# Strassen's seven block products in 14 of the 32 chunks of the first feed-forward stage

### What does this kernel compute?

```python
x = layernorm(x + attention(x))
h = silu(x @ w1.T * s1) * (x @ w2.T * s2)    # the stage that is changed: w1, w2 are 4096 x 1024
h = gelu(h @ h1.T * t1)                      # h1, h2 are 4096 x 4096
h = gelu(h @ h2.T * t2)
x = layernorm(x + h @ w3.T * s3)
```

### What does the change do?

In chunks 3, 5, ..., 29 of each pass the stage's two weight blocks and two halves of the rows are taken as a 2 x 2 block product with the 1024 inputs split into even and odd blocks of 128. Seven products of 4 matmuls each go into seven banks. VectorE forms the sums of the weights (`up_sums`, into `wadd[0]` and `wsub[0]`), once in a pass the sums and differences of the input (`x1_forms`, after the gate of chunk 0), and the combines (`up_combine`); ScalarE copies three products and takes the silu in two halves. The banks are given out in a ring of 8, there is one `s1t` in place of two, so that a silu waits for the gate before it, and `weight_sums` for the first hidden block stands ahead of VectorE's waits for chunk 31, not behind them. The host lays `wblk` out by blocks.

```diff
+UP7 = tuple(range(3, 30, 2))
...
+    def up_products(self, e, t, c):
+        s = self.s
+        raw = self.weights(("up", t, c)).rearrange("p (b k f) -> p b k f", b=4, k=4)
+        if c not in UP7:
...
+            return
+        e.wait_ge(s["usum"], 2 * seven_before(32 * t + c) + 2)
+        e.wait_ge(s["xform"], 8 * (t + 1))
+        for j in range(7):
+            self.wait_up_bank(e, t, c, j)
+            wk, wi = W_FORM[j]
+            wf = {"raw": raw, "add": self.wadd[0], "sub": self.wsub[0]}[wk]
+            ak, ai = A_FORM[j]
+            for k in range(4):
...
+                i = e.matmul(self.up_bank(c, j), wf[:, wi, k, :], x, start=(k == 0), stop=(k == 3))
+            i.then_inc(s["up_mm"], 1)
...
+    def up_sums(self, e, t, c):
...
+        e.tensor_add(out=self.wadd[0][:], in0=raw[:, 0:3], in1=raw[:, 1:4]).then_inc(s["usum"], 1)
+        e.tensor_sub(out=self.wsub[0][:], in0=raw[:, 0:2], in1=raw[:, 2:4]).then_inc(s["usum"], 1)
+
+    def x1_forms(self, e, t):
...
+        e.tensor_add(out=self.xadd[:, 0], in0=x12, in1=x11).then_inc(s["xform"], 1)
+        e.tensor_add(out=self.xadd[:, 1], in0=x11, in1=x22).then_inc(s["xform"], 1)
+        e.tensor_add(out=self.xadd[:, 2], in0=x22, in1=x21).then_inc(s["xform"], 1)
+        e.tensor_sub(out=self.xsub[:], in0=x12, in1=x22).then_inc(s["xform"], 1)
+        for k in range(4):
+            if k == 3 and t == 1:
+                e.wait_ge(s["store"], 16 * 8)
+            e.tensor_sub(out=self.xsub2[k], in0=x11[:, k], in1=x21[:, k]).then_inc(s["xform"], 1)
...
+    def up_combine(self, e, t, c):
...
+        e.wait_ge(s["ucopied"], 3 * f + 2)
+        e.wait_ge(s["gate"], gates(g))
+        e.tensor_add(out=tc[:], in0=tb[:], in1=ta[:]).then_inc(s["ucomb"], 1)
+        self.wait_up(e, g, M3)
+        e.wait_ge(s["ucomb"], 8 * f + 1)
+        e.tensor_add(out=ta[:], in0=self.up_bank(c, M3), in1=ta[:]).then_inc(s["ucomb"], 1)
...
+        self.wait_up(e, g, M6)
+        e.wait_ge(s["ucomb"], 8 * f + 7)
+        e.tensor_add(out=td[:], in0=td[:], in1=self.up_bank(c, M6)).then_inc(s["ucomb"], 1)
+        s2 = self.scl[:, 1, c:c + 1]
+        e.wait_ge(s["silu"], gates(g) + 2)
+        e.scalar_tensor_tensor(out=self.hid[:, 2 * (c % 2) + 1, c // 2, :], in0=tb[:], scalar=s2, in1=tc[:],
+                               op0=Alu.mult, op1=Alu.mult).then_inc(s["gate"], 1)
+        e.wait_ge(s["ucomb"], 8 * f + 8)
+        e.scalar_tensor_tensor(out=self.hid[:, 2 * (c % 2), c // 2, :], in0=td[:], scalar=s2, in1=ta[:],
+                               op0=Alu.mult, op1=Alu.mult).then_inc(s["gate"], 1)
...
+                if c == 31:
+
+                    e.wait_ge(s["up_mm"], up_count(32 * t + max(UP7) + 1))
+                    self.weight_sums(e, t, 0)
...
-                if c == 31:
-                    self.weight_sums(e, t, 0)
...
+                if c == 0:
+                    self.x1_forms(e, t)
+                    self.up_sums(e, t, min(UP7))
+                if c in UP7 and c + 2 in UP7:
+                    self.up_sums(e, t, c + 2)
```

More of the change, by code:

```diff
@@ L104, in piece_count, with seven_before, up_count, gates @@
     return 4 * sum(products(x) for x in range(r)) + (q + 1) * products(r)
+UP7 = tuple(range(3, 30, 2))
+def seven_before(g):
+    t, c = divmod(g, 32)
+    return t * len(UP7) + sum(1 for x in UP7 if x < c)
+def up_count(g):
+    return 2 * g + 5 * seven_before(g)
+def gates(g):
+    return g + seven_before(g)
+UP_BASE = [0]
+for _c in range(31):
+    UP_BASE.append(UP_BASE[-1] + (8 if _c in UP7 else 4))
+UP_BEFORE = {}
+_last = {}
+for _c in range(32):
+    for _j in range(7 if _c in UP7 else 4):
+        UP_BEFORE[_c, _j] = _last.get((UP_BASE[_c] + _j) % 8)
+    for _j in range(7 if _c in UP7 else 4):
+        _last[(UP_BASE[_c] + _j) % 8] = (_c, _j)
 SUB_AT = [max(2 * i + 1, 10 + i) if i < 15 else 31 for i in range(16)]
@@ L139, in __init__ @@
         self.d_wv = din("wv", [4, 128, 2, 1024])
-        self.d_up = din("wblk", [32, 128, 2, 8, 128])
+        self.d_up = din("wblk", [32, 128, 4, 4, 128])
         self.d_h = (din("h1t", [16, 4, 128, 4, 4, 128]), din("h2t", [16, 4, 128, 4, 4, 128]))
@@ L202, in __init__ @@
         self.tmp = [at(f"tmp{i}", TMP_O + 2 * i * KB1, [128, 512], F32) for i in range(3)]
-        self.s1t = [at(f"s1t{i}", TMP_O + 6 * KB1 - (8 - 4 * i) * KB1, [128, 1024], F32) for i in range(2)]
+        self.utmp = [at(f"utmp{i}", SUM_O + (8 + 2 * i) * KB1, [128, 512], F32) for i in range(4)]
+        self.s1t = at("s1t", SUM_O + 12 * KB1, [128, 1024], F32)
+        self.xadd = at("xadd", B_O + 16 * KB1, [128, 3, 4, 512], BF16)
+        self.xsub = at("xsub", B_O + 28 * KB1, [128, 4, 512], BF16)
+        self.xsub2 = [self.fadd[:, 0, 15, :], self.fadd[:, 1, 15, :], self.fadd[:, 2, 15, :], self.fsub[:, 0, 15, :]]
         self.s3 = at("s3", SUM_O, [128, 1024], F32)
@@ L209, in __init__ @@
             "xq_ld0 xq_ld1 f_t f_pt f_mm f_y f_bn f_mv f_lnv f_rstd f_nb f_x1 xt_mm xt_ev rows_st late x1_ld "
-            "up_mm silu gate fadd0 fsub0 fadd1 fsub1 wsum h_mm copied comb gelu dn_mm z_mul z_add z_bn z_mv z_lnv z_rstd z_nb z_last z_out store").split()
+            "up_mm ucopied ucomb usum xform silu gate fadd0 fsub0 fadd1 fsub1 wsum h_mm copied comb gelu dn_mm z_mul z_add z_bn z_mv z_lnv z_rstd z_nb z_last z_out store").split()
         self.s = {n: nc.alloc_semaphore(name=n) for n in names}
@@ L231, in piece @@
         if k == "up":
-            return self.d_up[x[2]].rearrange("p w a f -> p (w a f)")
+            return self.d_up[x[2]].rearrange("p b k f -> p (b k f)")
         if k == "h":
@@ L249, in wait_weight_used @@
         if x[0] == "up":
-            e.wait_ge(s["up_mm"], 2 * (32 * x[1] + x[2] + 1))
+            e.wait_ge(s["up_mm"], up_count(32 * x[1] + x[2] + 1))
         elif x[0] == "h":
@@ L332, in first_differences @@
         s = self.s
-        e.wait_ge(s["gate"], 32 * t + 2 * i + 2)
+        e.wait_ge(s["gate"], gates(32 * t + 2 * i + 2))
         if t == 0:
@@ L493, in tensor_program @@
                     e.wait_ge(s["z_mul"], 16)
[L494 to L504, removed]
+                self.up_products(e, t, c)
             for g in range(2):
@@ L535, in last_products, with up_bank, wait_up_bank @@
         return x
+    def up_bank(self, c, j):
+        b = (UP_BASE[c] + j) % 8
+        return self.ps[:, b * 512:(b + 1) * 512]
+    def wait_up_bank(self, e, t, c, j):
+        s = self.s
+        before = UP_BEFORE[c, j]
+        if before is None:
+            return
+        x, i = before
+        g = 32 * t + x
+        f = seven_before(g)
+        if x not in UP7:
+            e.wait_ge(s["silu" if i < 2 else "gate"], gates(g) + 1)
+            return
+        if i in (M5, M4, M3):
+            e.wait_ge(s["ucopied"], 3 * f + i + 1)
+        if i in (M3, M2, M1, M7, M6):
+            e.wait_ge(s["ucomb"], 8 * f + {M3: 2, M2: 6, M1: 7, M7: 5, M6: 8}[i])
+    def up_products(self, e, t, c):
+        s = self.s
+        raw = self.weights(("up", t, c)).rearrange("p (b k f) -> p b k f", b=4, k=4)
+        if c not in UP7:
+            for w in range(2):
+                for dd in range(8):
+                    for th in range(2):
+                        if dd == 0:
+                            self.wait_up_bank(e, t, c, 2 * w + th)
+                        i = e.matmul(self.up_bank(c, 2 * w + th), raw[:, (2, 0)[w] + dd % 2, dd // 2, :],
+                                     self.x1fm[:, dd, th * 512:(th + 1) * 512], start=(dd == 0), stop=(dd == 7))
+                i.then_inc(s["up_mm"], 1)
+            return
+        e.wait_ge(s["usum"], 2 * seven_before(32 * t + c) + 2)
[6 more added lines that the diff above has]
+            for k in range(4):
+                if ak == "raw":
+                    x = self.x1fm[:, 2 * k + (ai in (A21, A22)), (ai in (A11, A21)) * 512:(ai in (A11, A21)) * 512 + 512]
+                elif ak == "add":
+                    x = self.xadd[:, ai, k, :]
+                else:
+                    x = self.xsub[:, k, :] if ai == 0 else self.xsub2[k]
+                i = e.matmul(self.up_bank(c, j), wf[:, wi, k, :], x, start=(k == 0), stop=(k == 3))
+            i.then_inc(s["up_mm"], 1)
     def wait_bank(self, e, n):
@@ L570, in seven_products @@
         if i == 0 and g == 0:
-            e.wait_ge(s["gate"], 32 * t + 8 * q + 8)
+            e.wait_ge(s["gate"], gates(32 * t + 8 * q + 8))
             e.wait_ge(s["fadd0"], 16 * t + 4 * q + 4)
@@ L579, in seven_products @@
             if q == 0 and i == 0 and g == 0:
-                e.wait_ge(s["silu"], 32 * (t + 1) - (1 if n % 8 < 4 else 0))
-                e.wait_ge(s["gate"], 32 * (t + 1) - (1 if n % 8 < 4 else 0))
+                e.wait_ge(s["silu"], gates(32 * (t + 1) - (1 if n % 8 < 4 else 0)))
+                e.wait_ge(s["gate"], gates(32 * (t + 1) - (1 if n % 8 < 4 else 0)))
             elif q == 0:
@@ L629, in weight_sums @@
         e.tensor_sub(out=self.wsub[hp % 2][:], in0=raw[:, 0:2], in1=raw[:, 2:4]).then_inc(s["wsum"], 1)
```

(90 more changed lines are left out.)

### Where does the old version spend its time?

How to read it: one execution, slowest core, us unless ns; L and a number is a source line. 1 busy time by engine, 2 the same in 40 slices (tenths; PEclk the granted TensorE clock), 3 DMA queues, 4 the chain that set the end, 5 groups by cost and what they waited for, 6 DMA issues and landing times.

```text
span 2907.3 us, 37175 instructions; the slowest of 8 cores (2897.0 to 2907.3 us)
## 1 busy us (share of the span) xinstructions
PE 2856.1 (98%) x13712; PEld 1311.9 (45%) x13712; DVE 1221.0 (42%) x1795; ACT 631.8 (22%) x943; POOL 226.3 (8%) x432
## 2 busy tenths in 40 slices
PE   7999999999999999999999999999999999999998
PEld 3444444444444444444444444444444444444443
DVE  2333344452334444464444423333444464444414
ACT  1333333362111111111111202111111111111101
POOL 1000000100000000000000010000000000000000
PEclk9999999999999999999999999999999999999999
DMA  9330335754444555545555566444555555555553
GB/s 198 52 59 12 48 59 85 120 171 87 75 79 81 87 87 87 87 81 87 88 88 88 108 119 134 73 80 74 87 88 87 88 87 87 87 87 87 87 115 103
DMA packets 82271, 260.63 MB, mean 90 GB/s; under 512 B 18224, under 2 KB 18608, under 8 KB 81840
## 3 DMA queue, kind: packets, MB, share of 16 engines
q0 software_dynamic: 61632, 223.37, 46.3%
q1 hardware_dynamic: 18160, 26.49, 2.9%
q10 hardware_dynamic: 2304, 8.39, 0.9%
HBM read 466.88 MB, written 12.58 MB: 165 GB/s over the span
## 4 chain that ended last, share of the span: by engine, by line
PE 96%; DMA 2%; DVE 1%; issue 1%; SPq 0%; ACT 0%; ACTq 0%; DVEq 0%; POOLq 0%
PE ps L592 52%; PE ps L502 15%; PE ps L399 8%; PE ps L371 8%; PE ps L533 6%; PE ps L473 2%; PE ps L603 2%; PE pst L384 1%; DMA wb<-w3t 1%; PE ps L447 1%; DMA scl<-scales 1%; PE ps L437 1%; DVE z L792 0%; DVE z L795 0%; PE pst L420 0%
## 5 line engine op out<-in xcount | busy, mean ns | idle before, releaser
L628 DVE TENSOR_TENSOR wadd<-wb 128x1536 bf16<-128x1536 bf16 x248 | 237.3, 957 | 718.5 <-PE ps L592 664.7
L592 PE MATMUL ps<-hid,wadd 128*128 128x512 bf16 x1984 | 510.4, 380 | 4.8 <-DVE wsub L629 4.8
L592 PE MATMUL ps<-fsub,wb 128*128 128x512 bf16 x1984 | 470.7, 380 | 0.0
L592 PE MATMUL ps<-fadd,wsub 128*128 128x512 bf16 x1984 | 468.7, 379 | 0.0
L502 PE MATMUL ps<-x1fm,wb 128*128 128x512 bf16 x2048 | 442.4, 379 | 1.6 <-DVE y L736 1.6
L502 PEld LDWEIGHTS ps<-x1fm,wb 128*128 128x128 bf16 x2048 | 200.3, 98 | 243.5 <-issue 2.1
L592 PEld LDWEIGHTS ps<-hid,wadd 128*128 128x128 bf16 x1984 | 194.3, 98 | 240.3 <-issue 7.4
L592 PEld LDWEIGHTS ps<-fsub,wb 128*128 128x128 bf16 x1984 | 194.6, 98 | 235.5 <-issue 2.5
L592 PEld LDWEIGHTS ps<-fadd,wsub 128*128 128x128 bf16 x1984 | 194.1, 98 | 234.1
L949 ACT COPY tmp<-ps 128x512 f32<-128x512 f32 x62 | 36.4, 587 | 1015.6 <-PE ps L592 1015.6
L592 PE MATMUL ps<-fadd,wadd 128*128 128x512 bf16 x992 | 254.6, 379 | 0.0
(11 more groups left out here) (87 smaller groups left out, 1842.8 us busy)
## 6 DMA issues: line engine op xcount, KB each, us to landing
wb<-h1t POOLq DMA_DIRECT2D x128, 512.0 KB, 5.1
wb<-h2t POOLq DMA_DIRECT2D x128, 512.0 KB, 5.1
wb<-wblk POOLq DMA_DIRECT2D x64, 512.0 KB, 5.5
rxt<-xkt POOLq DMA_DIRECT2D x32, 512.0 KB, 13.2
rxk<-xk POOLq DMA_DIRECT2D x32, 512.0 KB, 13.2
wb<-w3t POOLq DMA_DIRECT2D x24, 512.0 KB, 5.7
xqt<-xqtok ACTq DMA_DIRECT2D x16, 512.0 KB, 3.5
out<-z SPq DMA_DIRECT2D x16, 512.0 KB, 2.7
```

Of the source, the lines that this page charges most:

```text
L592: x = e.matmul(ps[:, (n % 8) * 512:(n % 8 + 1) * 512], wf[:, wi, k, :], af[:, ai, 4 * q + k, :], start=(q == 0 and k == 0), stop=(q == 3 a ...
L628: e.tensor_add(out=self.wadd[hp % 2][:], in0=raw[:, 0:3], in1=raw[:, 1:4]).then_inc(s["wsum"], 1)
```

### How long did it take before?

| | |
|---|---|
| time, median of 3 runs | 2907.09 us |
| time of the profiled execution | 2908.81 us |
| span of its slowest core | 2907.3 us |
| TensorE busy | 2856.1 us, 98% |
| VectorE busy | 1221.0 us, 42% |
| ScalarE busy | 631.8 us, 22% |
| first stage, 660.0 to 881.1 us: TensorE, VectorE, ScalarE busy | 221.1, 64.8, 41.0 us |
| granted TensorE clock in that stretch | 1.00 |
| a 512 KB block of `wblk`, issue to landing | 5.5 us (median) |

### What did the forecast say?

TensorE was taken to set the time where the change acts: 2907.1 - 24.2 (matmuls) - 4.4 (gap) + 1.7 (small stalls) = 2880 us, with a range of 2873 to 2897 us.

### What happened to the run time?

The kernel now needs 1.0% less time.

The changed kernel takes 2876.04 us (2874.15 us in another execution), the kernel before 2904.31 to 2907.09 us. The ratio is 0.9896 with a 95% interval of 0.9867 to 0.9925, so the change saves about 30 us (22 to 39 us by the interval), 1%: within 2%.

What follows compares the result with a forecast made beforehand.

Steps and rivals of the forecast that it cites:

- 112 matmuls: First feed-forward stage, TensorE: 28 matmuls in place of 32 in 14 chunks of two passes, 0.216 us each, saves 24.2 us.
- The 0.217 us that it read there: Hidden stages, already by seven block products: 388.62 us for 1792, taken to show seven products cost no more per matmul.
- the term of 4.4 us: TensorE's wait before the hidden layer, 881.15 to 883.54 us: moving the weight sums earlier saves about 2.2 us a pass.
- 11.4 to 12.1 us of VectorE's work: VectorE's summed durations for a changed and a plain chunk, against 13.0 us of TensorE for 60 matmuls.
- The 1.7 us that were allowed for small stalls: Allowance added to the forecast time for small stalls, given as 1 to 2 us.
- the 26.9 us forecast: Net saving forecast: 24.2 us of matmuls and 4.4 us of gap, less 1.7 us for stalls.
- It fits, narrowly: VectorE's work in a pair of chunks, 11.4 to 12.1 us, stays within TensorE's 13.0 us.
- banks and weights are wanted several us after they come free: First-stage chunk pairs: TensorE needs banks and weights only several us after they are free; no exact size given.
- The strongest case for slower: VectorE's waits between dependent combines make TensorE wait for banks, 2 us per 28 changed chunks: 2936 us; over 2% slower, 0.03.

### Why the prediction came out right

The forecast was 2880 us, with a range of 2873 to 2897 us and a chance of 0.96 for a time within 2%. The measured time is 2876.04 us against 2904.31 to 2907.09 us before, a ratio of 0.9896 (0.9867 to 0.9925).

**The main cause: fewer matmuls on an engine that is the path.** The first feed-forward stage was one unbroken run of TensorE, 221.2 us in a pass. Four matmuls less in 14 chunks of each of two passes are 112 matmuls, at 0.216 us 24.2 us. With the seven products alone in the kernel the two stages, with the gap behind them, became 24.17 us shorter on one core. A changed chunk took 6.04 us and a plain one 6.91 us. The prediction priced a matmul by the hidden stages, where the seven products run already; the price held. The 0.217 us that it read there against 0.216 us in the first stage was no cost of the seven products but the slow start told next: without it the same 1792 products take 386.77 us, 0.216 us each.

**A second cause that has nothing to do with the seven products.** The prediction said that moving the first hidden block's weight sums ahead of VectorE's wait for chunk 31 closes a gap of TensorE, and took 4.4 us for it. With that move alone on the kernel before the gap was gone in both passes and the two stages with it were 4.83 us shorter; 2.2 us had been counted for a gap of 2.4 us. Left out was the clock: after the gap the granted clock of the first 4 us was 0.65 in the first pass, and the first 1792 hidden products took 388.62 and 386.93 us in the two passes, against 386.77 us where there was no gap. That is another 2.01 us on this core, so the term of 4.4 us measured 6.84 us. The move is 6.84 of the 31.01 us that the whole change took off there, more than a fifth. What the clock adds is not a fixed price: behind the same gap it was 0.16 us in some passes and 1.65 to 1.85 us in others, so that over the cores and kernels seen the move is worth about 5 to 8.5 us.

**What VectorE pays, and that it costs nothing.** The prediction put 11.4 to 12.1 us of VectorE's work in a pair of chunks against 13.0 us of TensorE, by adding up durations. The trace has 10.2 to 11.4 us busy of 12.95 us, because an operation that waits for nothing starts before the one ahead of it has ended (0.61 us from start to start, duration 0.69 us), and because the lighter pair has none of the differences of `hid` where the sum counted at least one. The 1.7 us that were allowed for small stalls did not come: TensorE was busy in all of the 209.09 us. That allowance, the 0.4 us of gap and the 2.0 us of clock are the 4.1 us by which the 26.9 us forecast fall short of the 31.0 us in the traces of one core. The timed ratio, about 30 us less with an uncertainty of 8 us, holds both.

**"It fits, narrowly" was right, but for another reason than was given.** The prediction added up durations only, and held that banks and weights are wanted several us after they come free. Two additions more on VectorE in each changed chunk, 1.4 us a pair in the trace, brought the time to 2895.91 us, 20 us more than without them, although VectorE was then busy only 83% of the stage. What the sum of durations left out are VectorE's waits: for ScalarE's copy ahead of the first combine, 0.8 us in the pair shown and 16.7 us over the stage, and 0.1 to 0.2 us wherever a combine waits for the one before it. With them a pair had 0.96 us left in which VectorE waited for TensorE, and in the later pairs 0.35 us or less. This is the margin that comes back in each pair; 1.4 us is more than it, and a pair went from 12.95 us to 13.3 us and then 13.9 to 14.3 us. And the result with the least reserve is not a bank but the weight sums of the next changed chunk, which stand behind both half gates and end 1.7 us before TensorE wants them. With the two additions TensorE waited in this stage, past its first product, for these sums and for nothing else: 14.2 us in the waits that the trace puts down to them.

**The other side.** The strongest case for slower was that VectorE's chain overruns a pair of chunks by 2 us, so that TensorE waits for banks, which would give 2936 us. The overrun is real, but its wait is the one for the weight sums. With four additions more a changed chunk cost 2.4 us more and the kernel took 2944.09 us, slower than before the change. With two it was still about 10 us faster than before.

Not tried were weight sums formed earlier in VectorE's order, and copies of ScalarE that do not wait for VectorE's gate. Whether either gives more room is open.

### What carries over to other kernels?

When the path is an unbroken run of one engine, a change is worth the instructions it takes off times their measured step, as long as the other engines keep up, and a stage that does the same thing already gives the price. Before loading a second engine, take from the trace not its busy share alone but two times. One is, for each result that the first engine waits for, the time between its end and its use, here 1.7 us for the weight sums. The other is how long the second engine waits for the first in each round, here 0.96 us and later 0.35 us or less of 12.95 us, with VectorE busy 79%: a load that comes in every round has to fit into this one. Work of 1.4 us in each pair of chunks, busy time 83%, already cost 20 us. And separate the parts of a diff: more than a fifth of this gain (6.84 of 31.01 us on one core) came from moving one call ahead of one wait.

### What did the runs show of the hardware that was not expected?

- An idle gap of TensorE of 2.4 us, after 221 us without one, lowered the granted clock behind it (0.65 and 0.92 over two stretches of 4 us in the first pass of one core; 1.00 in its second pass), and the 1792 products that followed took 388.42 to 388.62 us in 8 of 12 passes of the six cores of the kernel before whose chain shows them, and 386.93 us in 4. With the seven products alone, behind 209 us without a gap, it was 388.53 to 388.62 us in 6 of 12 passes and 386.93 to 386.99 us in 6. Without the gap all 12 of the kernel with the sums moved alone took 386.77 us. So the same gap costs 2.6 or about 4.2 us; what decides between them is open. The Trainium skill, in "TensorE: Matmul & The Clock Gate", section "What's actually happening", says that the clock gate is set by how busy the array has been recently; the traces agree.
- On VectorE a 128x512 f32 operation that waits for nothing started 0.59 to 0.61 us after the one before it, and one that waits for its predecessor's result 0.79 to 0.80 us after (734.88 to 735.68 us against 735.68 to 736.29 us), with the same 0.68 to 0.69 us of duration. The Trainium skill, in "VectorE: DVE Perf Modes", section "The DRAIN you can't avoid", reports no difference between a semaphore after each of eight copies and one after the last. That case is told of semaphores that are set, and no run here repeats it; where the next operation waits for the semaphore, the traces here show 0.19 us more.
- After the weight sums were done TensorE's first product came 0.66 us later (867.33 to 868.00 us), so that behind VectorE's 1.57 us of work the gap was 2.4 us long. Inside the stage, with the two additions, the first product came 0.35 us after such sums (753.34 to 753.69 us). In the code the hidden product stands behind more waits than the product of a changed chunk; whether that is the difference was not tested.
